# Attention normalised through 32x32 transposes on VectorE

**Profile.** The page is one execution under the profiler, slowest core; times in us unless marked ns, Lnnn a source line. Parts: engine busy times, 40 slices in busy tenths (PEclk is TensorE's granted clock), DMA queues, the critical chain, the costliest instruction groups (busy, mean ns, idle before and its releaser), DMA issues.

```text
span 5181.5 us, 98503 instructions
## 1 busy us (share of the span) xinstructions
PE 4398.8 (85%) x44239; PEld 1714.0 (33%) x44239; DVE 2251.3 (43%) x2569; ACT 3519.7 (68%) x3862; POOL 226.0 (4%) x452
## 2 busy tenths in 40 slices
PE   5599976599996999998665999999999987999657
PEld 2233322233332444443232333333333322333322
DVE  5333357122223666665442444444444442333354
ACT  3399942488885333333555999999999987999200
POOL 0000000000000000000000000000000000000000
PEclk8799987799998999999887999999999998999768
DMA  3644412642421111111226455555555544443068
GB/s 131 141 77 75 75 40 73 101 75 46 79 43 48 34 49 49 49 46 53 97 101 129 87 87 87 89 101 104 89 89 93 95 90 69 75 77 75 11 122 172
DMA packets 175914, 417.88 MB, mean 81 GB/s; under 512 B 24876, under 2 KB 27070, under 8 KB 164480
## 3 DMA queue, kind: packets, MB, share of 16 engines
q1 hardware_dynamic: 156544, 363.29, 35.8%
q0 software_dynamic: 18944, 48.26, 4.0%
HBM read 286.68 MB, written 95.55 MB: 74 GB/s over the span
## 4 chain that ended last, share of the span: by engine, by line
PE 48%; ACT 31%; DVE 10%; DMA 6%; issue 3%; SPq 2%; POOL 0%; ACTq 0%; DVEq 0%
ACT ring L934 27%; PE ps_b L690 14%; PE ps_a L663 11%; PE ps_a L810 8%; PE ps_b L663 4%; PE ps_b L794 3%; PE ps_b L574 2%; DMA arena<-weight_scratch 2%; DMA arena<-shift_scratch 1%; PE ps_a L574 1%; DVE arena L1084 1%; SPq L523 1%; DMA arena<-gate_scratch 1%; DVE arena L1092 1%; DVE arena L1090 1%
## 5 line engine op out<-in xcount | busy, mean ns | idle before, releaser
L934 ACT ACTIVATE ring<-ps_a 128x1024 f32<-128x1024 f32 (+1 forms) x2350 | 2338.6, 1095 | 234.8 <-PE ps_a L663 214.9
L690 PE MATMUL ps_b<-ring,vals 128*32 128x512 f32 x12288 | 1629.3, 595 | 18.5 <-issue 12.1
L663 PE MATMUL ps_a<-arena 97*32 97x512 bf16 (+1 forms) x17776 | 1353.4, 384 | 175.5 <-DMA arena<-shift_scratch 91.2
L1175 DVE COPY araw<-ps_b 128x1024 f32<-128x1024 f32 x96 | 117.6, 1225 | 2016.8 <-PE ps_b L690 2016.8
L934 ACT ACTIVATE ring<-ps_b 128x1024 f32<-128x1024 f32 x850 | 972.6, 1144 | 18.9 <-PE ps_b L663 18.7
L663 PEld LDWEIGHTS ps_a<-arena 97*32 97x32 bf16 (+1 forms) x17776 | 439.6, 95 | 1262.3 <-ACT ring L934 615.6
L1181 DVE RECIPROCAL zsum<-zsum 128x1024 f32<-128x1024 f32 x96 | 629.1, 6553 | 3.3
L663 PE MATMUL ps_b<-arena 97*32 97x512 bf16 x6800 | 544.5, 383 | 14.3 <-issue 8.0
L690 PEld LDWEIGHTS ps_b<-ring,vals 128*32 128x32 f32 x12288 | 385.8, 110 | 359.6 <-issue 59.2
L1018 ACT ACTIVATE arena<-ps_a,ring 128x512 f32<-128x512 f32 x256 | 175.9, 687 | 470.2 <-PE ps_a L810 469.8
L810 PE MATMUL ps_a<-arena,ring 128*128 128x512 f32 x1024 | 468.5, 601 | 12.2 <-DVE arena L1360 12.2
(11 more groups left out here) (192 smaller groups left out, 2571.1 us busy)
## 6 DMA issues: line engine op xcount, KB each, us to landing
arena<-qp_scratch SPq DMA_DIRECT2D x336, 256.0 KB
arena<-kp_scratch SPq DMA_DIRECT2D x240, 256.0 KB
arena<-gate_scratch SPq DMA_DIRECT2D x128, 256.0 KB, 4.6
arena<-weight_scratch SPq DMA_DIRECT2D x128, 256.0 KB, 8.6
val_scratch<-vals SPq DMA_DIRECT2D x24, 1024.0 KB, 6.5
vals<-val_scratch SPq DMA_DIRECT2D x24, 1024.0 KB, 17.3
vals<-ktok_scratch SPq DMA_DIRECT2D x24, 1024.0 KB, 16.2
att<-anorm POOLq DMA_DIRECT2D x320, 64.0 KB, 2.4
```

The costliest lines, as they stand in the source:

```text
L663: ins = pe.matmul(into[c:c + 32, lo:lo + HALF], keys[:, c:c + 32], q_op[u][0:K, h, lo:lo + HALF], start=True, stop=True)
L690: ins = pe.matmul(acc[32 * j:32 * j + 2 * D, lo:lo + HALF], v, tile[:, lo:lo + HALF], start=(what == 0), stop=(what == order[-1]), skip_gr ...
L934: act.activation(ring[:, (st % 2) * GH + j, 0:width], scores[(st * GH + j) % len(scores)][:, 0:width], ACT.Exp, scale=scale).then_inc(prob ...
L1175: dve.tensor_copy(araw[:], acc[:]).then_inc(acc_used, 1)
```

**Starting point.**

| what | value |
|---|---|
| median of 3 executions | 5185.54 us (5185.07 to 5189.36) |
| the profiled execution, its own time | 5183.52 us |
| its span | 5181.5 us |
| TensorE matmuls busy | 4398.8 us (85%) |
| ScalarE busy | 3519.7 us (68%) |
| VectorE busy | 2251.3 us (43%) |
| multiply into `anorm` (L1184), x96 | 117.6 us, mean 1225 ns |
| copy out of the accumulator (L1175), x96 | 117.6 us, mean 1225 ns, idle before it 2016.8 us |
| shares of the chain of waits by engine | PE 48%, ACT 31%, DVE 10%, DMA 6% |

**Task.**

```python
w = jnp.einsum('bct,bcs->bts', q * scale, k * scale)
w = jax.nn.softmax(w.astype(jnp.float32), axis=-1).astype(qkv.dtype)
a = jnp.einsum('bts,bcs->bct', w, v).reshape(b, c, L)
...
for _ in range(UPDATE_STEPS_MAX):
    attn = jax.nn.softmax(jnp.einsum('bhqd,bhkd->bhqk', q, k) / scale, axis=-1)
    new_q = jnp.einsum('bhqk,bhkd->bhqd', attn, k)
    diff = jnp.linalg.norm(new_q - q)
    q = jnp.where(diff > UPDATE_EPS, new_q, q)
```

**Patch.** The copy out of the accumulator becomes a transpose of each 32x32 block. After it, the partition is the place within a block of 32 places, and the 32 columns of a block are the head's 16 sums and 16 equal denominators. So one column in 32 is inverted (32 columns in all), the 16 columns of sums of each block are multiplied by that inverse, broadcast over them, and a second transpose puts the result into `anorm` in its former layout. Its denominator rows, which no store reads, are no longer divided. The shuffle that spread the denominators and the full-width reciprocal are gone. Waits and semaphores stay where they were.

```diff
                         dve.wait_ge(norm_done, NORM_START + group)
                         dve.wait_ge(pv_done, step_at + len(order) + PV_START)
-                        dve.tensor_copy(araw[:], acc[:]).then_inc(acc_used, 1)
+                        dve.transpose(araw[:], acc[:]).then_inc(acc_used, 1)
                         dve.wait_ge(acc_used, ACC_START + group + 1)
                         dve.sem_inc(waited, 1)
                         chain = Chain(dve, "vec_att", group, 2)
 
-                        chain.link(dve.stream_shuffle(zsum[:], araw[:], [D + p % D for p in range(2 * D)]))
-                        chain.link(dve.reciprocal(zsum[:], zsum[:]))
+
+                        blocks, inverse = araw[:].rearrange("p (k e) -> p k e", e=2 * D), zsum[:, 0:L // 32].rearrange("p (k o) -> p k o", o=1)
+                        chain.link(dve.reciprocal(inverse, blocks[:, :, D:D + 1]))
+                        chain.link(dve.tensor_tensor(blocks[:, :, 0:D], blocks[:, :, 0:D], inverse.to_broadcast([128, L // 32, D]), ALU.mult))
 
                         dve.wait_ge(norm_free, NORM_START + group)
-                        dve.tensor_tensor(anorm[:], araw[:], zsum[:], ALU.mult).then_inc(norm_done, 1)
+                        dve.transpose(anorm[:], araw[:]).then_inc(norm_done, 1)
```

**Outcome.** About level: a run takes 0.3% more time than it did.

| | before | after |
|---|---|---|
| median of 11 executions each | 5186.7 us (5179.47 to 5195.03) | 5203.78 us (5186.98 to 5216.15) |
| ratio after / before, 95% interval | | 1.003 (1.0017 to 1.0042) |
| the profiled execution: its own time / its span | 5183.52 / 5181.5 us | 5186.98 / 5185.0 us |

The change made the kernel some 17 us slower; 5162 us was forecast. The profiled execution of after is the fastest of its eleven, so its trace shows only 3.5 us of the 17 and understates the loss.

A forecast was written before the change was run, and what follows sets the result against it. ScalarE's exponentials and TensorE were taken to set the pace inside attention rounds, with VectorE showing only at round ends. 5185.5 less 26 plus 3 gave 5162 us, range 5153 to 5176 (8 in 10).

The forecast's parts named there:

- The end of a round gets 6.5 us shorter.: Where a round ends, the normalisation falls from 10.4 to 4.0 us, taken as 6.5 us off the path.
- Four such ends, 26 us.: The chain of waits holds the full-width reciprocal at four places; four times 6.5 us takes 26 us off.
- The transpose holds the accumulator longer, 3 us in all.: In 80 plain and update groups, the first transpose frees the accumulator later than the copy: 0.04 us each, 3 us added.
- "The rest of the 7.7 us of VectorE time saved per group is idle time won.": Inside the rounds, away from the four ends, VectorE's saved time only adds to its idle time; no gain or loss.
- The rival, a transpose at half rate with 5240 us,: A 2.3 us transpose holds TensorE 0.9 us in 80 groups, 72 us; about 5240 us; slower by over 0.2% 0.11.

**Why the prediction was wrong.**

The main cause of the outcome: the shorter normalisation issues each group's 256 KB store 6.8 us earlier (4.1 us instead of 10.9 us after the accumulator is read). The store of a batch's last group then goes out at the start of the loads for a later batch, thirteen large transfers that fill the DMA engines until some 30 us after that read, and these loads end 1.2 us later (31.0 instead of 29.8 us). TensorE's instruction blocks, which come through the same DMA engines, land late, and TensorE stands still, in stalls that the profile calls "issue" as no data dependence ends them. When only that store was held back by three steps of TensorE, with VectorE left as changed, the ratio to the kernel before went from 1.003 (1.0017 to 1.0042) to 0.997 (0.9955 to 0.9984): 0.6%, or 31 us, from the place of one store in two.

- **The end of a round gets 6.5 us shorter.** Right and slightly low: the chain at the end took 3.76 us instead of 10.55, 6.8 us less. The transposes cost 1.25 us (1.36 was assumed), the reciprocal of 32 columns 0.35 (0.25), the half-wide multiply 0.69 (0.65).
- **Four such ends, 26 us.** Three gave it: 7.7, 10.6 and 9.8 us less, from the last read of a round to the next stage. They gave more than 6.8 us each; with the useless reciprocal put back everywhere but at these ends they gave 5.8, 6.7 and 10.2, so single stretches vary by some us. The fourth, behind the last update round, gave nothing (83.1 to 83.3 us). There, too, the store goes out into running loads. In the chain of waits its piece of 6.30 us before became 13.57 us after:

```profile
4267.50 6.30 DMA att<-anorm
```

```profile
4268.48 13.57 DMA att<-anorm
```

  The first row is of before, the second of after: the store was issued sooner after the read and landed at 4282.05, 19.6 us behind it, where before it had been 18.8. Being on the chain of waits was taken as proof that a piece would give back its length; behind it stood a transfer that filled the gap.
- **The transpose holds the accumulator longer, 3 us in all.** Right: the median group went from 29.34 to 29.37 us, 0.03 us over some 80 groups, 2.4 us; TensorE's wait for the read stayed at 1.4 us.
- **"The rest of the 7.7 us of VectorE time saved per group is idle time won."** This is the step that failed: it put the effect of the saved time inside the rounds at nothing. VectorE's time cost nothing there, but its end is the start of a store. With a useless reciprocal put back on VectorE in all but the last group of each round the kernel took 5176.5 us, ratio 0.9979; with GpSimd holding the stores instead it took 5176.8 us, ratio 0.9971. So neither the transposes nor an idle VectorE is to blame. The traces give the same account: 29.2 us won outside the rounds, 32.7 us lost inside them, some 22 of these in the stalls. The 7.7 us doesn't follow from the prediction's own sum either: 10.4 less 4.0 us is 6.4, and 6.8 us was measured (2251.3 less 1595.0 us over 96 groups).
- **The rival, a transpose at half rate with 5240 us,** named the right side but not the cause: the transpose ran at 1.25 us.

How far the mechanism is shown. The three largest rows of TensorE's stalls in "issue" add up to 51.1 us before, 73.4 us after and 54.3 us with the useless reciprocal. All 32 of these stalls over 0.3 us before, and all 45 after, end 1.2 to 2.0 us after one of the 347 instruction blocks has landed, where only 10% of all attention matmuls start 1.1 to 2.15 us after a landing. So these stalls are waits for an instruction block. With 256 KB more of loads per batch, and nothing else changed, the loads end 0.8 us later and the kernel before took 5193.5 us, ratio 1.002 (1.0006 to 1.0034). What stays argued is that the block is late because it stands behind the loads: the traces show when its packet runs, not when TensorE asked for it.

The sizes fit roughly. The span without the three rows of stalls fell from 5130.4 to 5111.6 us, 18.8 us; three ends of 6.8 us, less the 2.4 us for the longer hold of the accumulator, would be 18.0. The kernels with held stores end near 0.997. The prediction's 26 us less 3 would give 0.9956, but their fourth end gave nothing either (83.4 us with the one store held, 83.1 before), and three ends of 6.5 us less 3 would give 0.9968.

Two things stay open. Of the 32.7 us lost inside the rounds, some 10 stand in none of the three rows of stalls. And which loads a store may meet without harm isn't settled: with the store held by six steps the ratio was 0.9997, and with the values loaded ahead of the keys it was 1.0152.

**What to carry to other kernels.**

An engine with idle time still sets when the transfer behind it starts; before calling its saved time free, look at what the DMA engines carry at the new moment, by windows cut at fixed distances from the event that moves. In an unrolled kernel whose load bursts fill the DMA engines, look for waits in "issue" inside a run of equal matmuls and count them before and after. Here the shorter chain paid only where the store kept its former place, by one more wait on GpSimd (ratio 0.997) or by idle work put back on VectorE (0.9979).

**What was not expected of the hardware.**

Fewer microseconds of VectorE work cost time, and 591 us of useless VectorE work won it back. A transpose of 128x1024 f32 in 32x32 blocks took 1250 ns from PSUM and 1245 ns in SBUF, less than the shuffle's 1361 ns and near the copy's 1225. The Trainium skill, Vector Engine (DVE) Microarchitecture Reference, section 3.8 The reshape front-end and per-opcode configuration, gives the transpose mode one element per cycle per lane; the copy's and the transpose's nearly equal times agree with it.

A stall of TensorE can also cost clock. In the kernel after, the window of a stall of 2.62 us (4112.20 to 4115.20) has a granted clock of 0.86, where the one ahead of it has 1.00. The two windows behind it (us, busy time of PE, PEld, DVE, ACT and POOL with counts, granted clock, DMA share, GB/s) show 0.57 and then 1.00 again, that is part of the time at the lower of the two levels, 1.2 GHz, before it is back at 2.4 GHz:

```profile
4115.20:4118.20 3.00, 3.00 (x28) 1.37 (x24) 2.78 (x5) 1.94 (x2) 1.92 (x4) 0.57 0.43 72
4118.20:4121.20 3.00, 3.00 (x44) 1.48 (x40) 2.90 (x4) 2.45 (x3) 0.00 (x0) 1.00 0.14 21
```

In the window at 0.57 TensorE started 28 matmuls, in the one ahead of the stall 42. ScalarE, fed by them, was busy for 1.94 of those 3 us. Not every stall does this: in the kernel before, one of 2.59 us ended at 4398.44, and the 5 us behind it have a granted clock of 1.00.
